# A decoder layer on one core: the short convolution's chain of transposes placed in the middle of each period

**Trace summary.** The page is one execution under the profiler, slowest core; times in us unless marked ns, Lnnn a source line. Parts: engine busy times, 40 slices in busy tenths (PEclk is TensorE's granted clock), DMA queues, the critical chain, the costliest instruction groups (busy, mean ns, idle before and its releaser), DMA issues.

```text
span 1125.7 us, 12503 instructions
## 1 busy us (share of the span) xinstructions
PE 655.9 (58%) x4298; PEld 486.7 (43%) x4298; DVE 789.3 (70%) x1274; ACT 655.4 (58%) x917; POOL 141.0 (13%) x151
## 2 busy tenths in 40 slices
PE   0213442517347777787668677758775796593800
PEld 0112331316236644664555466536643673452500
DVE  1916799868886886987697767976797697416155
ACT  7767745385336675667556556656565666463533
POOL 1100000000010130013001201120011012030211
PEclk9955686568758996998789878987888898696955
DMA  9501422001002000200020002000100100203225
GB/s 362 218 0 59 185 74 75 1 0 57 0 0 76 1 1 1 94 1 1 0 95 1 1 0 93 0 0 4 71 0 0 50 27 1 75 1 126 80 103 195
DMA packets 18398, 59.88 MB, mean 53 GB/s; under 512 B 1712, under 2 KB 1712, under 8 KB 15280
## 3 DMA queue, kind: packets, MB, share of 16 engines
q1 hardware_dynamic: 18352, 59.29, 14.3%
HBM read 46.70 MB, written 12.58 MB: 53 GB/s over the span
## 4 chain that ended last, share of the span: by engine, by line
PE 33%; DVE 27%; ACT 20%; issue 17%; DMA 2%; POOL 1%; DVEq 0%; SPq 0%; ACTq 0%; POOLq 0%
PE big L1350 11%; PE hid L1496 8%; PE pair L1508 6%; ACT work L533 3%; PE two L1401 2%; DVE work L1059 2%; DVE work L1052 2%; ACT work L597 2%; DVE work L994 2%; ACT work L596 2%; DVE sm L974 1%; ACT work L712 1%; PE two L1430 1%; ACT work L608 1%; DVE work L882 1%
## 5 line engine op out<-in xcount | busy, mean ns | idle before, releaser
L1496 PE MATMUL hid<-work,w_late 128*128 128x256 f16 x1024 | 133.9, 289 | 14.7 <-ACT work L704 12.3
L1508 PE MATMUL pair<-w_late,work 128*128 128x512 f16 x512 | 129.5, 402 | 3.5 <-POOL work L459 3.5
L1350 PE MATMUL big<-work,w_x 128*128 128x256 bf16 x1024 | 126.3, 285 | 5.6 <-DVE work L994 5.6
L459 POOL TENSOR_TENSOR work<-work 128x512 f16<-128x512 f32 x64 | 85.7, 1340 | 344.2 <-ACT work L714 344.2
L1496 PEld LDWEIGHTS hid<-work,w_late 128*128 128x128 f16 x1024 | 105.0, 103 | 41.4 <-ACT work L704 15.3
L1350 PEld LDWEIGHTS big<-work,w_x 128*128 128x128 fp8e4 x1024 | 105.4, 103 | 22.3 <-issue 6.1
L994 DVE TENSOR_TENSOR work<-big,work 128x512 f32<-128x512 f32 x96 | 63.6, 684 | 66.8 <-PE big L1350 66.3
L704 ACT ACTIVATE work<-hid,pk,sc 128x256 f32<-128x256 f32 x128 | 67.7, 557 | 61.1 <-PE hid L1496 58.4
L1350 PE MATMUL big<-work,w_dt 128*128 128x256 bf16 x512 | 79.2, 333 | 2.6 <-issue 2.6
L712 ACT ACTIVATE work<-work,sc 128x512 f32<-128x512 f32 x64 | 46.2, 723 | 55.7 <-PE pair L1508 54.5
L1508 PEld LDWEIGHTS pair<-w_late,work 128*128 128x128 f16 x512 | 52.4, 103 | 60.4 <-issue 12.0
(11 more groups left out here) (183 smaller groups left out, 1482.3 us busy)
## 6 DMA issues: line engine op xcount, KB each, us to landing
work<-x SPq DMA_DIRECT2D x16, 512.0 KB, 5.4
work<-w SPq DMA_DIRECT2D x8, 1024.0 KB, 4.9
work<-wx SPq DMA_DIRECT2D x7, 1024.0 KB, 23.9
w_late<-wdt SPq DMA_DIRECT2D x4, 1024.0 KB, 13.8
work<-ctxt SPq DMA_DIRECT2D x8, 512.0 KB, 4.1
x_dram<-work SPq DMA_DIRECT2D x8, 512.0 KB, 3.1
y_dram<-work SPq DMA_DIRECT2D x16, 256.0 KB, 2.0
work<-x_dram SPq DMA_DIRECT2D x8, 512.0 KB, 5.9
```

The lines of the kernel that those rows point to most:

```text
L459: g.tensor_tensor(hl[:, o], h[:, o], hh[:, o], ALU.subtract).then_inc(hl_done.sem, 1)
L1350: last = t.matmul(big[use % NB][:, j], w[:, k, n0 + j * P:n0 + (j + 1) * P], rhs[:, k], start=(k == 0), stop=(k == kn - 1))
L1496: last = t.matmul(hid[i][:], w1v[:, k, m * P:(m + 1) * P], part_[:, k], start=(k == 0 and n == 0), stop=(k == KD - 1 and n == 1))
L1508: last = t.matmul(pair[i][:], part_[:, o, i * P:(i + 1) * P], w2v[:, m], start=(m == 0 and n == 0), stop=(m == KH - 1 and n == 1))
```

**Timings so far.**

| what | us |
|---|---|
| time, median of 3 runs (lowest to highest) | 1127.34 (1126.48 to 1129.25) |
| the profiled execution: its own time / its span | 1127.52 / 1125.7 |
| DVE busy | 789.3 (70% of the span) |
| PE busy (matmul) | 655.9 (58%) |
| ACT busy | 655.4 (58%) |
| POOL busy | 141.0 (13%) |
| granted TensorE clock, mean | 0.791 of full speed |

**Reference program.**

```python
x = layernorm(x + mixer(x))       # the mixer itself adds x once more
x = layernorm(x + wkv(time_decay, time_first, k=x, v=ctx))
x = layernorm(x + ffn(x))         # ternary weights, gelu, 4-bit output with one scale for the whole tensor

# mixer, x is (8, 256, 512), inner = 1024; bitlinear = 8-bit rows times ternary weights
xp = bitlinear(rmsnorm(x) * norm_w, input_proj_w)
xc = depthwise_conv1d(xp, conv_w, conv_b)            # 4 taps along the 256 positions
dt = clip(softplus(bitlinear(xc, dt_proj_w)), 0.001, 1)
b_t, c_t = clip(split(bitlinear(xc, x_proj_w)), -5, 5)
alpha = exp(clip(dt * A, -10, 0)); prefix = cumprod(alpha)
y = prefix * cumsum(dt * b_t / shift(prefix)) * tanh(c_t)
out = bitlinear(silu(nan_to_num(y)), out_proj_w)
```

**Patch.** No instruction is added or taken away on purpose; the steps of `body(b)` are put in another order on ACT, DVE, PE and POOL. The convolution's hops now stand between FFN steps on PE and ACT, and between the second half of the scans, `values`, the weighted sums (`wkv_below`, `wkv_above`) and `state` on DVE. The products for `dt` of the next sequence and their reading move from the head of a period to its end, with the last FFN outputs between their halves. `keys` moves from after FFN step 7 to after step 2, and `silu` to the end. On POOL, which is left out below, `mixed_rsqrt` goes ahead of `x_scaled` and `mixer_rsqrt` ahead of `hidden_low`.

```diff
@@ -778,41 +778,41 @@
                 denominator(0)
 
             def body(b):
-                at(x_squares, b + 2)
                 at(softplus_exp, b + 1, 0)
                 at(softplus_exp, b + 1, 1)
+                at(x_squares, b + 2)
                 at(softplus_log, b + 1, 0)
                 at(softplus_log, b + 1, 1)
+                at(alpha, b + 1, 0)
                 at(y_rounded, b, 0)
-                at(alpha, b + 1, 0)
                 at(x2_high, b - 1)
                 at(alpha, b + 1, 1)
                 at(y_rounded, b, 1)
-                at(gelu, b - 1, 0)
                 at(y_channels, b, 0)
                 at(x_transposed, b + 2)
-                at(gelu, b - 1, 1)
+                at(sum_abs, b + 1, 0)
                 at(y_channels, b, 1)
-                at(sum_abs, b + 1, 0)
-                at(gelu, b - 1, 2)
+                at(gelu, b - 1, 0)
                 at(sum_abs, b + 1, 1)
-                at(tanh, b + 1)
-                at(gelu, b - 1, 3)
                 at(conv_tap, b + 2, 0)
                 at(conv_tap, b + 2, 1)
+                at(tanh, b + 1)
+                at(gelu, b - 1, 1)
+                at(gelu, b - 1, 2)
+                at(keys, b)
+                at(gelu, b - 1, 3)
                 at(gelu, b - 1, 4)
+                at(conv_rounded, b + 2, 0)
                 at(gelu, b - 1, 5)
+                at(conv_rounded, b + 2, 1)
                 at(gelu, b - 1, 6)
+                at(conv_channels, b + 2, 0)
                 at(gelu, b - 1, 7)
-                at(keys, b)
-                at(conv_rounded, b + 2, 0)
-                at(silu, b + 1, 0)
-                at(silu, b + 1, 1)
-                at(conv_rounded, b + 2, 1)
-                at(conv_channels, b + 2, 0)
                 at(conv_channels, b + 2, 1)
                 at(row_scales, b + 2)
                 at(denominator, b)
+                at(silu, b + 1, 0)
+                at(silu, b + 1, 1)
 
             run(act, prologue, body)
 
@@ -1239,23 +1239,23 @@
                 conv_scales(2, 1)
                 wkv_below(0)
                 wkv_above(0)
+                product_out(2, DT_OUT, 0)
+                product_out(2, DT_OUT, 1)
 
             def body(b):
-                at(x_maximum, b + 2)
-                at(product_out, b + 1, DT_OUT, 0)
-                at(product_out, b + 1, DT_OUT, 1)
                 at(average, b - 1)
                 at(product_out, b + 1, B_OUT, 0)
                 at(mixed, b - 1)
+                at(product_out, b + 1, B_OUT, 1)
+                at(mixed_norm, b - 1)
                 at(y_scales, b, 0)
-                at(mixed_norm, b - 1)
+                at(x_maximum, b + 2)
                 at(ffn_out, b - 2)
-                at(product_out, b + 1, B_OUT, 1)
                 at(x2_low, b - 1)
-                at(x_quantised, b + 2)
-                at(y_scales, b, 1)
                 at(decay, b + 1, 0)
                 at(dt_b, b + 1, 0)
+                at(y_scales, b, 1)
+                at(x_quantised, b + 2)
                 at(recurrence, b + 1, 0)
                 at(product_out, b + 1, C_OUT, 0)
                 at(decay, b + 1, 1)
@@ -1263,23 +1263,25 @@
                 at(recurrence, b + 1, 1)
                 at(largest, b + 1, 0)
                 at(product_out, b + 1, C_OUT, 1)
+                at(projected, b + 2)
                 at(prefix, b + 1, 0)
+                at(mixer_out, b)
                 at(finite, b + 1, 0)
-                at(projected, b + 2)
+                at(mixer_norm, b)
+                at(conv, b + 2, 0)
+                at(conv, b + 2, 1)
                 at(largest, b + 1, 1)
+                at(conv_scales, b + 2, 0)
+                at(values, b)
                 at(prefix, b + 1, 1)
+                at(conv_scales, b + 2, 1)
                 at(finite, b + 1, 1)
-                at(mixer_out, b)
-                at(conv, b + 2, 0)
-                at(mixer_norm, b)
-                at(conv, b + 2, 1)
+                at(wkv_below, b)
                 at(state, b + 1, 0)
-                at(conv_scales, b + 2, 0)
                 at(state, b + 1, 1)
-                at(values, b)
-                at(wkv_below, b)
-                at(conv_scales, b + 2, 1)
                 at(wkv_above, b)
+                at(product_out, b + 2, DT_OUT, 0)
+                at(product_out, b + 2, DT_OUT, 1)
 
             run(dve, prologue, body)
 
@@ -1568,38 +1570,40 @@
                 conv_channels(2, 0)
                 conv_channels(2, 1)
                 conv_rows(2)
+                products(2, DT_OUT, 0)
+                products(2, DT_OUT, 1)
 
             def body(b):
-                at(products, b + 1, DT_OUT, 0)
-                at(products, b + 1, DT_OUT, 1)
                 at(products, b + 1, B_OUT, 0)
                 at(average_back, b - 1)
+                at(products, b + 1, B_OUT, 1)
                 at(y_tokens, b, 0)
-                at(products, b + 1, B_OUT, 1)
+                at(products, b + 1, C_OUT, 0)
                 at(x2_transposed, b - 1)
                 at(y_tokens, b, 1)
-                at(products, b + 1, C_OUT, 0)
                 at(ffn, b - 1, 0)
                 at(y_channels, b, 0)
                 at(x_transposed, b + 2)
-                at(ffn, b - 1, 1)
                 at(y_channels, b, 1)
                 at(products, b + 1, C_OUT, 1)
+                at(projected, b + 2)
+                at(mixer_out, b)
+                at(ffn, b - 1, 1)
                 at(ffn, b - 1, 2)
-                at(projected, b + 2)
+                at(keys, b)
                 at(ffn, b - 1, 3)
-                at(mixer_out, b)
                 at(ffn, b - 1, 4)
+                at(conv_tokens, b + 2, 0)
                 at(ffn, b - 1, 5)
+                at(conv_tokens, b + 2, 1)
                 at(ffn, b - 1, 6)
+                at(conv_channels, b + 2, 0)
                 at(ffn, b - 1, 7)
-                at(keys, b)
-                at(conv_tokens, b + 2, 0)
-                at(ffn_last, b - 1)
-                at(conv_tokens, b + 2, 1)
-                at(conv_channels, b + 2, 0)
                 at(conv_channels, b + 2, 1)
                 at(conv_rows, b + 2)
+                at(products, b + 2, DT_OUT, 0)
+                at(ffn_last, b - 1)
+                at(products, b + 2, DT_OUT, 1)
 
             run(pe, prologue, body)
 
```

More of the change, by code:

```diff
@@ L483, in body @@
             def body(b):
+                at(mixed_rsqrt, b - 1)
                 at(x_scaled, b + 2)
-                at(mixed_rsqrt, b - 1)
+                at(mixer_rsqrt, b)
                 at(hidden_low, b - 1, 0)
@@ L489, in body @@
                 at(hidden_low, b - 1, 3)
-                at(mixer_rsqrt, b)
                 at(hidden_low, b - 1, 4)
```

**Outcome.** The kernel now needs 7.2% less time.

The changed kernel takes 1047.55 us (median of 4 runs, 1044.89 to 1049.68) against 1128.27 us (4 runs, 1126.48 to 1129.25) on the same chip: ratio 0.9283, 95% interval 0.926 to 0.9305. The profiled execution spans 1043.1 us, 82.6 us less than 1125.7.

The account below looks back on a forecast made before the run. It took dependence through steps in fixed order, above all the convolution's hops, as the bound. 19.3 - 3.6 - 3 = 12.7 us a period, 63 us over five, plus 4 us: 1127 - 67 = 1060 us, range 1028 to 1095.

Parts of the forecast that it names:

- Three VectorE waits of 19.3 us a period would mostly go: On VectorE before the second scan, the row maximum and the first dt product: work moved into the hops removes most of 19.3 us.
- The picture behind them: At the convolution's hops each engine waits with nothing else in its list; about 15 us of VectorE work moves in.
- FFN steps between the hops fill PE: On PE, which stood 7.79 us before the convolution's transposes back: the change puts FFN steps into the hops.
- The last FFN outputs between the halves of the dt products would cost VectorE 3.6 us a period: At the dt products: VectorE waits for the second half about as long as the last FFN outputs take, 3.62 us.
- 3 us for hops held up by FFN steps and for table loads: Allowance of 3 us a period: hops may wait for an FFN step to finish, and `keys` between gelus costs ACT table loads.
- 12.7 was forecast: Net gain in us per period with a convolution chain: 19.3 - 3.6 - 3.
- 63 was forecast: Gain in us over the five periods (sequences 3 to 7) that hold a convolution chain: 5 x 12.7.
- where 4 was: Gain of 4 us in the last periods, since `keys` of the last sequence comes ahead of five FFN steps.
- The way to a slower kernel: Hops wait for FFN steps' own chain of gelu, subtraction and buffers: 3 us a period longer, near 1142 us; slower 0.09.

**Why the prediction was right on the whole, and where it was off.**

The kernel went from 1128.27 to 1047.55 us; 1060 us was forecast, with a range of 1028 to 1095.

**The main cause.** In a steady period VectorE's idle time fell from 25.7 us (109.0 us less 83.3 busy) to 5.2 us (92.1 less 86.9), because the convolution's chain of hops now starts earlier and runs with other work ready on VectorE, and on PE and ACT, between its hops. The traces show where a period's time lies. In the table, the lead is the time from the first dt product of one sequence to the first transpose of the next one's hops, and the hops run from there to the next first dt product (us, mean of five periods of each kernel):

| kernel | lead | hops | time of the kernel |
|---|---|---|---|
| before | 87.1 | 20.6 | 1128.27 |
| changed | 73.9 | 17.9 | 1047.55 |
| VectorE's new order alone, `silu` moved out of its way on ACT | 89.0 | 16.8 | 1129.44 |
| the new orders of PE, ACT and POOL alone | 85.0 | 23.4 | 1142.85 |
| the same, `x_maximum` moved on VectorE | 88.3 | 23.5 | 1156.96 |
| changed, FFN steps 5 to 7 put back ahead of the hops | 85.3 | 16.6 | 1096.84 |

Of the gain in a period some 13 us is lead and under 3 us is hops. That the whole gain takes both sides is shown. VectorE's new order alone shortens the hops but not the lead: VectorE saves its work for the hops and waits ahead of them, and what is left of the gain is lost behind the last hops. The new orders of the other engines alone stretch the hops and hardly shorten the lead: VectorE has spent its work, and waits at the hops' end. Such mixed orders also make waits of their own, of which only two were moved out of the way. Whether a smaller part of either side, such as `keys` alone, gives most of the gain was not tested.

**Three VectorE waits of 19.3 us a period would mostly go: right.** They were 5.53 us before a scan, 6.40 us before the row maximum and 7.36 us before the first dt product, and are 0, 0.28 and 0 us. The picture behind them was off: it was said that the hops leave every engine with nothing else in its list, and that work moved into them would fill VectorE. VectorE was busy 15.52 of 20.7 us in the hops before (636.6 to 657.3 us), and is busy 16.30 of 16.8 us now. The amount of work in them hardly changed. What changed most is that the hops come earlier.

**FFN steps between the hops fill PE: right.** With FFN steps 5 to 7 put back ahead of the hops and all else kept, the kernel took 1096.84 us: 49.3 us lost, with VectorE waiting 7.79 us for the row maximum. Ahead of the hops these three steps make the lead 11.4 us longer (85.3 for 73.9).

**The last FFN outputs between the halves of the dt products would cost VectorE 3.6 us a period: this step failed.** The changed kernel has waits of 0.76 and 1.06 us there. With the dt products put back in one piece behind those outputs the waits were the same, and the kernel took 1047.2 us. VectorE reaches the dt products only at 615.95 us, when the outputs, begun at 612.80 us, are nearly done; until then it is in the last of the weighted sums. The charge was taken from the engine that runs the step, without asking when the other one comes for the result. Where VectorE comes early, as with its old order, `x_maximum` moved, beside the new orders of the others, the wait is there: 3.78 us.

**3 us for hops held up by FFN steps and for table loads: this did not come as a wait either.** The hops took 16.8 us in three of five periods with the FFN steps in them, and 16.6 us with those steps put back ahead of them. In the other two they took 19.0 and 20.2 us, but there VectorE was late for the row maximum, 2.4 us after the transposes in one, behind scans that POOL had slowed; it did not wait for an FFN step. ACT has two table loads more in a period (9 of 1.283 us for 7), one for `keys` between gelus and one that was not foreseen, for `silu` just ahead of the next exponentials; but ACT has slack, busy 67.7 of 92.1 us.

**What was left out: VectorE's busy time grew,** from 83.3 to 86.9 us a period. So idle time fell by 20.5 us, busy time rose by 3.6, and the period shrank by 16.9 us, where 12.7 was forecast. The five periods were not all alike, 105.4 to 109.2 us before and 89.5 to 94.2 now. From the first row maximum of sequence 2 to the last of sequence 7 they gave 80.2 us (463.1 for 543.3), where 63 was forecast, and the rest of the profiled span gave 2.4 us, where 4 was. That the forecast came within 12.5 us of the measured time is in part luck: 6.6 us a period of charges that did not come and 3.6 us of busy time left out pull opposite ways.

**The way to a slower kernel,** hops lengthened by FFN steps that wait for gelu, subtraction and buffers, to 1142 us, did not happen. But a partial change shows how near another lay: VectorE's order with ACT's old one took 1169.43 us, since `silu` held ACT for 10.24 us ahead of a hop.

**The clock and the shorter hops.** The granted clock was 0.70 of full speed in the hops before, a mixture of the levels 1.2 and 2.4 GHz after PE had stood idle up to 7.79 us at a time, and is 1.00 in the hops now (592.5 to 609.3 us); eight transposes back took 1.97 us in the one and 1.09 us in the other. But the clock is not what made the hops shorter. With FFN steps 5 to 7 ahead of the hops the clock in them was 0.67 (624.1 to 640.7 us), the transposes back took 1.97 us, and the hops still took 16.6 us. VectorE's order did it, as the kernel with that order alone shows too: 16.8 us. Before, the second set of transposes ended at 642.07 us and VectorE read it at 646.96, behind half of `state`, `values` and `wkv_below`; in the changed kernel the set ends at 597.90 us and is read at 598.83. It stays open how much of the shorter lead is the clock, whose mean over a period rose from 0.86 to 0.93.

**What to carry to other kernels.**

Where engines run fixed lists, a chain of short hops between them wants independent work in the list of every engine that it touches, and the lists have to be changed together: half of this change was worth nothing or cost up to 40 us. Before charging a delay on one engine to the path, look when the consumer arrives; and when a wait vanishes from one step, look whether it stands before the next. The Trainium skill, Perfetto Trace Analysis, Optimization Strategy, advises to find the gaps on the most contended engine and what blocks it, and to interleave regimes with different limits. The trace agrees with both: VectorE had 25.7 us of gaps a period, and interleaving three FFN steps with the hops was worth 49.3 us.

**What the hardware showed.**

Some VectorE instructions stretch when POOL (GpSimd) works beside them. Four scans of the same shape in the changed kernel's timeline, without and with POOL's subtraction:

```profile
654.39 2.41 DVE L1052 TENSOR_TENSOR_SCAN work<-work 128x256 f32<-128x256 f32 x4
...
680.84 1.84 POOL L459 TENSOR_TENSOR work<-work 128x512 f16<-128x512 f32 x1 [5.54 <-ACT work L714]
...
681.58 4.31 DVE L1052 TENSOR_TENSOR_SCAN work<-work 128x256 f32<-128x256 f32 x4
...
684.02 1.33 POOL L459 TENSOR_TENSOR work<-work 128x512 f16<-128x512 f32 x1 [1.33 <-ACT work L714]
```

The second group takes 1.90 us longer, and both POOL instructions fall into it. The Trainium skill, SBUF — State Buffer, Who interferes with whom, says that a VectorE instruction with two SBUF inputs contends with a GpSimd instruction that reads SBUF, and that the later one is held until the other is done. The trace agrees for scans with two SBUF inputs: two of the four took 1.65 and 1.57 us instead of 0.66, and each of these ends about 0.55 us after the POOL instruction that was running when it began.

The largest stretch is at another place. A clamp of the products, 0.69 us alone, takes 2.78 us beside `x_scaled` on POOL:

```profile
617.27 0.69 DVE L1000 TENSOR_SCALAR work<-work 128x1024 f32<-128x1024 f32 x1
...
629.28 2.36 POOL L448 TENSOR_TENSOR work<-work,norm_b 128x1024 f32<-128x1024 f32 x1
629.41 2.78 DVE L1000 TENSOR_SCALAR work<-work 128x1024 f32<-128x1024 f32 x1
```

This happens once in each of the five periods of the changed kernel and in none of the kernel before, so 2.1 of the 3.6 us of added busy time are this clamp. The FFN's subtraction stretched VectorE before as well (one instruction of a period took 2.00 us for 1.22), so only a part of what it costs now is new. That undoing these overlaps would give the time back is not tested by a run.
